# One set of programs for weights' products, key and value stage and dense attention

## The edit

The three Blocks become one, entered in `build`. The raw weights of the first part move into the space of `v`, so that the tiles of the key and value stage have their own memory and their loads are issued right behind those of the weights. TensorE's bias products go to banks 5 and 7, behind a wait for all eight copies. The key and value stage has no loops: its eight blocks are written out with waits on constants. Four tiles of x are normalized together (one step on GpSimd instead of four), the value halves of the next block are made at the end of a block instead of behind its first product, and x has eight tile buffers in place of two. Attention's engines wait for single buffers (banks, `g`, `v`, stores) where the end of a Block stood. GpSimd has no wait ahead of its copies of the edge matrix. At the end of the kernel the work of `mlp` on its first block is put between the last two heads, the turns are put between chunks of the last head, and the load of block 2 is issued ahead of the loads of x1.

```diff
 weight_products:
-            pe.wait_ge(product_copied, 2)
+            pe.wait_ge(product_copied, 2 * T)
...
 keys_and_values, SyncE:
             load_key(0)
-            for n in range(2):
-                sp.dma_start(x_tile[:, n], xv[n]).then_inc(x_in[n], 16)
+            for n in range(T):
+                load_x(0, n)
             sp.dma_start(ident[:], d["ident"]).then_inc(ident_in, 16)
             load_value(0)
-            with sp.Fori(0, B - 1) as m:
...
+            made["store_halves"](sp, halves_stored)
+            for m in range(B):
+                if m + 1 < B:
+                    sp.wait_ge(key_low, m + 1)
+                    load_key(m + 1)
+                    sp.wait_ge(value_low, m + 1)
+                    load_value(m + 1)
...
 TensorE:
             pe.wait_ge(ident_in, 16)
-            with pe.Fori(0, B) as m:
+            pe.wait_ge(product_copied, 2 * T + 3)
+            for m in range(B):
...
 ScalarE, behind the four tiles of a block:
+                if m + 1 < B:
+                    high_of_values(m + 1)
+                    relu(m + 1, 0)
...
 VectorE, within block m:
-                            dve.wait_ge(value_high, m + 1)
-                            nc.vector.tensor_tensor(value_half[:, 1], value_t[:], value_half[:, 0], ALU.subtract).then_inc(value_low, 1)
...
+                    if m + 1 < B:
+                        if n == 0:
+                            stats_of(m + 1, 0)
+                            stats_of(m + 1, 1)
+                        if n == 1:
+                            low_of_keys(m + 1)
+                            stats_of(m + 1, 2)
+                            stats_of(m + 1, 3)
+                        if n == 2:
+                            spread_of(m + 1)
+                        if n == 3:
+                            low_of_values(m + 1)
...
 attention, SyncE:
+            sp.wait_ge(*made["last_even_tiles"])
+            sp.wait_ge(*made["first_h_stored"])
             sp.dma_start(h_t[:].rearrange("p a t i -> p (a t i)"), ht_dram[0]).then_inc(h_in, 16)
+            made["last_stores"]()
+            for stored, value in made["h_stored"]:
+                sp.wait_ge(stored, value)
             load_block(0)
 TensorE:
+            pe.wait_ge(*made["keys"])
+            for free, value in made["banks"]:
+                pe.wait_ge(free, value)
+            scores(0)
             pe.wait_ge(ones_in, 1)
-            scores(0)
+            for done, value in made["values"]:
+                pe.wait_ge(done, value)
...
 mlp, SyncE:
             load_enc(1, 1)
+            sp.wait_ge(turned, 4)
+            load_enc(2, 0)
             sp.wait_ge(*made["last_head_used"])
             for par in range(2):
                 load_x1(par, par)
...
 TensorE:
-            turn(0, 0, range(4))
-            made["last_chunks"](6, 8)
+            turn(0, 0, (0, 1))
+            made["last_chunks"](5, 7)
+            turn(0, 0, (2, 3))
+            made["last_chunks"](7, 8)
 ScalarE:
             exp_neg(0, 0)
-            made["last_gates"]()
+            made["last_gates"](2)
+            made["last_gates"](3)
             exp_neg(1, 1)
 VectorE:
             signs(0, 0, 1)
-            made["last_cells"]()
+            made["last_cells"](2)
             elu(0, 0)
             signs(1, 1, 1)
+            made["last_cells"](3)
+            dve.wait_ge(*made["second_head_used"])
+            low_turned(0, 0, (0, 1))
             elu(1, 1)
-            dve.wait_ge(*made["second_head_used"])
-            low_turned(0, 0, range(4))
+            low_turned(0, 0, (2, 3))
```

More of the change, by code:

```diff
@@ L45, in wait_alone, with views, weight_products @@
     eng.sem_inc(carrier, 1)
[L48 to L73, removed]
+def views(words, *shapes):
+    result, start = [], 0
+    for shape in shapes:
+        size = 1
+        for n in shape:
+            size *= n
+        names = "abcdefg"[:len(shape)]
+        result.append(words[:, start:start + size].rearrange(f"p ({' '.join(names)}) -> p {' '.join(names)}",
+                                                             **dict(zip(names, shape))))
+        start += size
+    return result
+def weight_products(nc, sems, block, d, keep, psum, w_half_dram, room):
     T, WIDE = 4, 512 + 2 * HEADS
@@ L83, in sem @@
             return sems.new((name))
[L85 to L91, removed]
+        wk, wq, wv, wm, w_all, a_rows, w_a, bm, bq, bk, bv, w_half = views(
+            room, *[(T, 512)] * 4, (T, WIDE), (2, 512), (1, 512), (1, 512), (1, T), (1, T), (1, T), (T, WIDE))
+        w_a, bm, bq, bk, bv = (x[:, 0] for x in (w_a, bm, bq, bk, bv))
+        w_half = w_half.rearrange("p t n -> p (t n)").bitcast(F16).rearrange("p (a t n) -> p a t n", a=2, t=T)
         loaded_qk, loaded_vm, loaded_heads = sem("loaded_qk"), sem("loaded_vm"), sem("loaded_heads")
-        product_done, product_copied, halves_stored = sem("product_done"), sem("product_copied"), sem("halves_stored")
+        product_done, product_copied = sem("product_done"), sem("product_copied")
         wa_step, halves_done, high_done = sem("wa_step"), sem("halves_done"), sem("product_high")
-        block = ctx.enter_context(nc.Block())
         @block.sync
@@ L128, in _ @@
                     for o in range(T):
-                        last = nc.tensor.matmul(psum[:, 0, col + e:col + e + 1], w[:, o, e * P:(e + 1) * P],
+                        last = nc.tensor.matmul(psum[:, 5, col + e:col + e + 1], w[:, o, e * P:(e + 1) * P],
                                                 bias[:, o:o + 1], start=(o == 0), stop=(o == T - 1))
             for o in range(T):
-                last = nc.tensor.matmul(psum[:, 0, 2 * T:2 * T + 1], bk[:, o:o + 1].broadcast_to([P, P]),
+                last = nc.tensor.matmul(psum[:, 5, 2 * T:2 * T + 1], bk[:, o:o + 1].broadcast_to([P, P]),
                                         bq[:, o:o + 1], start=(o == 0), stop=(o == T - 1))
@@ L135, in _ @@
             for o in range(T):
-                last = nc.tensor.matmul(psum[:, 1, :], bv[:, o:o + 1].broadcast_to([P, P]), wm[:, o, :],
+                last = nc.tensor.matmul(psum[:, 7, :], bv[:, o:o + 1].broadcast_to([P, P]), wm[:, o, :],
                                         start=(o == 0), stop=(o == T - 1))
@@ L177, in _, with keys_and_values @@
             dve.wait_ge(product_done, 2 * T + 2)
-            nc.vector.tensor_tensor(keep["bvm"][:], psum[:, 1, :], bm[:], ALU.add).then_inc(product_copied, 1)
-def keys_and_values(nc, sems, d, keep, psum, g, v, c_all, ht_dram):
+            nc.vector.tensor_tensor(keep["bvm"][:], psum[:, 7, :], bm, ALU.add).then_inc(product_copied, 1)
+        return {"product_done": product_done, "product_copied": product_copied, "halves_done": halves_done,
+                "store_halves": store_halves, "bias_rows": bias_rows}
+def keys_and_values(nc, sems, block, made, d, keep, psum, g, v, c_all, ht_dram, w_half_dram):
     T, B = 4, 8
@@ L196, in keys_and_values @@
         v_sum = sb("v_sum", [P, 2, 512])
-        x_tile = sb("x_tile0", [P, 2, 512])
         h_stage = sb("h_stage", [P, 2, 2, T, 256], F16)
-        stats, sums, scale = sb("stats0", [P, 6]), sb("sums0", [P, 4]), sb("scale0", [P, 2])
+        stats, sums = sb("stats0", [P, T, 6]), sb("sums0", [P, T, 2])
+        power, spread = sb("power0", [P, T]), sb("spread0", [P, T])
+        scale, shift = sb("scale0", [P, 2, T]), sb("shift0", [P, 2, T])
         ident = sb("ident0", [P, P])
+        sb("gap0", [P, 296])
+        x_tile = [sb(f"x_tile0{par}", [P, T, 512]) for par in range(2)]
         x_in, stage_stored = ([sem(f"{n}{i}") for i in range(2)] for n in ("x_in", "stage_stored"))
@@ L204, in keys_and_values @@
         key_high, key_low, value_high, value_low = (sem(n) for n in ("key_high", "key_low", "value_high", "value_low"))
-        ident_in, exponent_in = sem("ident_in0"), sem("exponent_in0")
+        ident_in, exponent_in, halves_stored = sem("ident_in0"), sem("exponent_in0"), sem("halves_stored")
         tile_done, bank_free = sem("tile_done"), sem("bank_free")
-        c_done, c_free = sem("c_done"), sem("c_free")
-        g_high_done, v_high_done, v_sum_free = (sem(n) for n in ("g_high", "v_high", "v_sum_free"))
-        stats_done, sums_done, rstd_done, norm_done, h_done = (sem(n) for n in ("stats_s0", "sums_s0", "rstd0", "norm0", "h0"))
+        c_done, c_copied = sem("c_done"), sem("c_copied")
+        g_high_done, v_high_done, v_low_done = (sem(n) for n in ("g_high", "v_high", "v_low"))
+        stats_done, sums_done, spread_done, rstd_done, shift_done, h_done = (
+            sem(n) for n in ("stats_s0", "sums_s0", "spread_s0", "rstd0", "shift_s0", "h0"))
         turned, high_done, low_done = (sem(n) for n in ("turned0", "high0", "low0"))
-        block = ctx.enter_context(nc.Block())
+        product_done, product_copied, halves_done = made["product_done"], made["product_copied"], made["halves_done"]
         kv = d["keyT"].rearrange("(t p) m -> p t m", p=P)
@@ L231, in store_h, with load_x @@
```

(172 more changed lines are left out.)

91 lines of the change are left out of this document (33 added, 58 removed).

## The program it belongs to

```python
h = jnp.maximum(_layernorm(x, axis=-1), 0.0)
q = h @ Wq.T + bq; k = key @ Wk.T + bk; v = value @ Wv.T + bv
scores = jnp.einsum('nd,md->nm', q, k) / scale
adj_scores = scores * adj
adj_scores = jnp.where(jnp.abs(adj_scores) < 1e-05, -1000000000.0, adj_scores)
prob = jax.nn.softmax(adj_scores, axis=-1)
x = x + jnp.einsum('nm,md->nd', prob, v) @ Wm.T + bm
# second layer: layernorm and relu again, 8 heads of graph attention on adj,
# elu, four dense layers, added to x
```

## The kernel as it stood

| what | us |
|---|---|
| median of three runs | 3223.95 |
| the profiled execution's own time | 3223.02 |
| its span | 3221.0 |
| TensorE busy | 3051.8 (95%) |
| weights' products, TensorE's matmuls | 9.4 to 55.5 |
| key and value stage, first to last matmul | 66.2 to 279.1 |
| first matmul of dense attention | 288.1 |
| last matmul of graph attention's last head | 3075.0 |
| granted clock, 38 to 50 and 50 to 95 | 0.75 and 0.80 |
| granted clock, 3060 to 3080 and 3080 to 3100 | 0.74 and 0.66 |

### Profiler output for the unedited kernel

How to read it: one execution, slowest core, us unless ns; L and a number is a source line. 1 busy time by engine, 2 the same in 40 slices (tenths; PEclk the granted TensorE clock), 3 DMA queues, 4 the chain that set the end, 5 groups by cost and what they waited for, 6 DMA issues and landing times. The chain is left out here.

```text
span 3221.0 us, 89256 instructions
## 1 busy us (share of the span) xinstructions
PE 3051.8 (95%) x29188; PEld 2391.1 (74%) x29188; DVE 2454.1 (76%) x4448; ACT 2074.6 (64%) x3270; POOL 267.3 (8%) x350
## 2 busy tenths in 40 slices
PE   7998599999999999999995989999999999999989
PEld 4445466666666666666643779999999999999944
DVE  3665788888888888888833788888888888888765
ACT  1454444544454444444414589999999999999665
POOL 0221000000000000000005340000000000000000
PEclk8999799999999999999997999999999999999989
DMA  4444313333333333333304241112115111112134
GB/s 146 154 155 111 68 62 77 79 81 81 78 85 85 85 85 85 85 85 85 72 16 127 69 127 51 54 54 64 47 51 186 51 48 47 53 55 62 46 139 155
DMA packets 205715, 269.01 MB, mean 84 GB/s; under 512 B 12192, under 2 KB 152736, under 8 KB 203232
## 3 DMA queue, kind: packets, MB, share of 16 engines
q1 hardware_dynamic: 195808, 224.37, 21.6%
q0 software_dynamic: 9728, 41.95, 7.4%
HBM read 271.20 MB, written 62.19 MB: 104 GB/s over the span
## 5 line engine op out<-in xcount | busy, mean ns | idle before, releaser
L1512 PE MATMUL psum<-x_parts,upper 128*128 128x195 bf16 x8192 | 1167.6, 248 | 14.5 <-DVE upper L1400 14.5
L1512 PE MATMUL psum<-x_parts,lower 128*128 128x130 f16 x8192 | 1167.2, 221 | 0.0
L1354 ACT ACTIVATE gate<-s_row,gate_d 128x512 int8<-128x512 f32 x1792 | 1100.0, 709 | 45.3 <-DMA s_row<-srow_dram 33.4
L1512 PEld LDWEIGHTS psum<-x_parts,upper 128*128 128x128 fp8e4 x8192 | 798.3, 97 | 16.3 <-issue 12.7
L1512 PEld LDWEIGHTS psum<-x_parts,lower 128*128 128x128 fp8e4 x8192 | 800.8, 98 | 0.1
L489 PE MATMUL psum<-h_t,g 128*128 128x256 f16 x6144 | 680.0, 274 | 47.9 <-DVE strip L551 34.9
L489 PEld LDWEIGHTS psum<-h_t,g 128*128 x6144 | 604.0, 98 | 124.5 <-issue 48.7
L504 PE MATMUL psum<-v,prob 128*128 (+1 forms) x1024 | 389.3, 380 | 0.0
L506 PE MATMUL psum<-v,prob 128*128 (+1 forms) x1024 | 389.2, 380 | 0.0
L505 PE MATMUL psum<-v,prob 128*128 (+1 forms) x1024 | 389.2, 380 | 0.0
L682 ACT ACTIVATE weight<-strip 128x512 f32 x256 | 161.3, 630 | 345.3 <-DVE strip L551 344.5
(11 more groups left out here) (183 smaller groups left out, 2896.2 us busy)
## 6 DMA issues: line engine op xcount, KB each, us to landing
adj<-adjT SPq DMA_DIRECT2D x256, 256.0 KB, 2.6
edges<-edge_dram SPq DMA_DIRECT2D x64, 512.0 KB, 3.9
edge_dram<-adjT POOLq DMA_DIRECT2D x32, 512.0 KB, 11.5
s_row<-srow_dram SPq DMA_DIRECT2D x64, 256.0 KB, 3.4
key_t<-keyT SPq DMA_DIRECT2D x8, 1024.0 KB, 5.5
x_tile<-x SPq DMA_DIRECT2D x32, 256.0 KB, 3.1
value_t<-valueT SPq DMA_DIRECT2D x8, 1024.0 KB, 5.3
ht_dram<-h_stage SPq DMA_DIRECT2D x16, 512.0 KB, 2.9
```

Source lines behind the costliest of these rows:

```text
L1354: ins = nc.scalar.activation(gate[:, c % RING, a], s_row[:, h % 2], ACT.Sign, scale=1.0, bias=node["gate_d"][:, t:t + 1, gr * GROUP + h])
L1512: return nc.tensor.matmul(psum[:, h % 2 * SUBS + s, cols], stationary, x[:, h, tile].rearrange("p q c -> p (q c)"), start=start, stop=stop ...
```

## On the chip

New time over old: 0.987, so faster.

The kernel after takes 3180.98 us (median of four runs, 3177.79 to 3182.28), against 3224.53 us before on the same chip: ratio 0.987, 95% interval 0.9855 to 0.9886. The forecast was 3183 us within 3168 to 3200.

The account below looks back on a forecast made before the run. TensorE bounds the stretch up to dense attention and loses idle time there. Gains 9 + 19 + 2 + 13 = 43 us take 3224 to 3181; allowing for other waits it said 3183 us, range 3168 to 3200.

Parts of the forecast that it names:

- Inside the stage: Key and value stage: 212.9 us against eight undisturbed blocks' 193; 14.2 are six low-value-half waits, rest slower matmuls; gain 19.
- the block taken as undisturbed: Key and value stage: a block without disturbance takes 250.46 - 226.38 = 24.1 us, eight of them 193 us.
- First joint: Between bias products and keys: TensorE's idle 10.7 us goes, waiting for all eight copies costs about 2 back; gain 9.
- Second joint: From the stage to attention: VectorE's first product still waits for the adjacency, edge copies start some 3 us earlier; gain 2.
- The end of the kernel: Last heads and dense layers: turns filled by chunks, exponential moved forward, block 2 loaded ahead of x1; gain 8 + 5 = 13.
- The 5 for the load of block 2: End of the kernel: loading block 2 ahead of x1 ends VectorE's 5.35 us idle; gain 5.
- The 8: End of the kernel: chunks fill the turns' 6.63 us wait, about half the exponential's stall comes back; gain 8.
- The way to the other side: Written-out stage: TensorE waits for instructions while loads fill DMA engines, 8 us per block, about 3240 us; slower given 0.03.

## Looking back

### Why the prediction was right, and where its steps were not

**The main cause.** The kernel became 43.5 us faster, and 23.4 us of the profiled 44.9 lie in the key and value stage, where TensorE no longer idles; 8.5 and 2.5 us lie at the two joints and 11.1 us at the end of the kernel. What held TensorE up in the stage was a chain through three engines: each tile's statistics on VectorE, GpSimd's power, VectorE's shift and ScalarE's relu, in step with the copies. It took 26.9 us in a block against TensorE's 23.7, and TensorE's first value product came at that distance in every block from the third on, also where its own matmuls were slow. With a norm per tile put back into the kernel after, and all else left as far as that allows, the stage went from 189.5 to 222.8 us and the kernel to 3210.6 us. So the stage gains nothing without the norm made for four tiles together. The 222.8 us are more than the 212.9 before the change, as the relu of a block's first tile there also stands behind a copy of 1.9 us; the run shows that the norm is needed, not what it brings by itself.

**Inside the stage, forecast 19, measured 23.4: right in size, wrong in the reason.** The prediction put the gap down to the six waits for the low value halves (14.2 us), which a new order would end, and the rest to slower matmuls behind them. With the halves moved early in the kernel before, those waits went, 14.8 us of others came, and the kernel took 3222.9 us against 3221.65, no change; with the halves moved back in the kernel after it took 3179.77 us against 3180.98, again no change. The label of a wait named the last link of a chain that was too long as a whole. The size came out by luck in the reasoning: whatever takes the chain out of the way leaves TensorE's own work of a block, and that was what the forecast had counted. The 4.4 us that are missing: the block taken as undisturbed (24.1 us) itself held a wait of 0.24 us for the value halves and took 0.4 us more than the 23.66 after, which is 3.4 us in eight blocks, and the forecast rounded its 20 us down to 19. In the stage before, three groups of 24 matmuls behind idle time took 7.04, 8.21 and 6.86 us in place of 5.34 and the first one 7.21; the stage's granted clock was 0.96, and it is 1.00 after. The 1.7 and 2.9 us lost in the first two are no loss beside the waits: the next wait was 1.44 and 0.24 us in place of 3.1.

**First joint, forecast 9, measured 8.5: right.** TensorE starts on the keys at 57.8 us in place of 66.2. The forecast was that the load of the keys and their halves, done behind the products, would take the idle 10.7 us away, and that the new wait for all copies would cost about 2 us. The wait cost 1.4 us and the bias products ran longer, 18.3 us (39.6 to 57.9) in place of 16.6, at a granted clock of 0.63 in place of 0.69 over these stretches. With the first loads issued behind the products again, the key halves came 9.9 us behind them; the kernel took 3197.85 us, as bias columns that TensorE needs came another 7 us later.

**Second joint, forecast 2, measured 2.5: right in size.** TensorE's first score starts 2.7 us behind the stage's last turn in place of 9.0, but VectorE's first masked product waits for the adjacency as forecast, 18.3 us behind it in place of 20.8. The adjacency's load still waits for the last stores and is issued 6 us behind the last turn in both. It landed after 12 us in place of 15, and the edge copies of GpSimd start 4 us ahead of it in place of 0.1; that the one comes from the other, as the forecast had it, no run tested.

**The end of the kernel, forecast 8 + 5, measured 5.3 + 5.8.** The 5 for the load of block 2 held: with that load put back behind the loads of x1, the stretch behind the last head took 146.0 us in place of 140.1, while the whole time rose by 2.7 us, which is within the scatter of four runs. The 8 was too high. It took the 6.63 us gap at the turns as filled and about half of the stall at the exponential as regained. The turns between chunks did fill the gap: TensorE has no idle time from 3019 to 3036 us. But the exponential moved a head earlier now meets its load, which was issued 20.0 us ahead of VectorE's first use before (3011.22 to 3031.26) and is issued 6.5 us ahead now (2977.48 to 2983.97). VectorE waits 4.55 us for it, the last heads' cells stand behind it, and TensorE's longest wait behind the exponential grew from 1.7 to 6.4 us. Its waits in the stretch fell from 11.6 us in all to 7.3. The timelines of VectorE and of TensorE after:

```profile
2983.97 1.23 DVE L1793 TENSOR_SCALAR neg<-words 128x2048 f32<-128x2048 f32 x1 [4.55 <-DMA words<-enc_dram]
2991.42 0.69 DVE L1435 TENSOR_TENSOR lower<-gate,edges 128x512 int32<-128x512 int32 x1 [6.22 <-ACT gate L1395]
```

```profile
2994.70 0.32 PE L1553 MATMUL psum<-x_parts,upper 128*128 128x195 bf16 x1 [6.38 <-DVE upper L1441]
```

No experiment was made on this step; it is read from the two traces.

**The way to the other side did not come.** The prediction's strongest objection was that TensorE would wait for its instructions in the written-out stage, 8 us in each of eight blocks (that would be 3247 us, not the about 3240 it gave). The written-out stage shows no wait of TensorE for instructions, and with nothing but its loops written out the kernel before took 3220.67 us against 3221.65, ratio 0.9996 with the interval across 1.

What stays open: the norm of four tiles together was not tried alone in the kernel before, so it is shown that the stage's gain goes without it, not that it comes from it alone. Nor were the loops or the two buffers for x put back into the kernel after. The 0.6 us that the middle of the kernel takes longer are unexplained.

### What to carry to other kernels

When several in-order engines follow TensorE in step, add up the chain from one hand-over to the next and compare it with TensorE's work per step; if it is longer, the wait that the trace names is only where the shortfall shows, and moving that piece of work moves the wait. A sign of such a chain is that TensorE starts the same step at the same distance in every round (26.9 us here), however long its own work took in between. Cut the chain: make small results for several tiles at once, a block ahead, so that no engine waits for them in the middle of its copies. When work is moved earlier, check that its load is issued earlier by as much.

### What the runs showed of the hardware

GpSimd's power of 128x1 elements took 0.55 us and of 128x4 elements 1.01 us. In the chain per tile each power cost VectorE a wait of 0.66 us, 2.6 us in a block; the power for four tiles cost it 1.1 us once.

The same idle time did not cost the same in clock: behind 3.1 us of idle time a group of 24 matmuls took 7.04 us at 131 us, 5.35 at 185 and 8.21 at 212 in the kernel before. So a gap of 3.1 us can cost nothing more or nearly as much again behind it; here the next wait took up the first and the third of these losses.

The first adjacency strips (256 KB) landed 12 to 15 us after their issue beside the edge copies of GpSimd, where the median of all of them is 2.6 us. The Trainium skill's page "DMA: Bandwidth & Descriptors" (Queues, rings and completion order) has each DMA engine take turns between the queues that have work, a packet at a time; the traces agree in so far as load and copies are under way together: the two copies landed 10 and 15 us after their issue, and the load, issued 4 us behind them after the change and 0.1 us before it, landed within about 1 us of the second. That they took turns by packets no run here shows, as none took the copies away.
